# A local-attention block on one core: second normalisation folded, first one moved to ScalarE, maxima read from the query stack

## What was changed

The second normalisation is folded into the second layer. With m the mean of a row and r its reciprocal root, r(x2 - m) @ S is r times (x2 @ S'), where S' is the sign matrix less its column means. So PE transposes `x2` itself, the multiplication by r (`rs2`, now two columns) is done when the product is added to `x2`, and the sign matrix is centred once: PE sums it over ones (`sum_signs`) at the end of slot 0, and DVE subtracts (`centre_signs`).

The first normalisation moves from DVE to ACT, as x*r + (-m*r) with r and -m*r as per-partition operands. POOL makes -m*r with two more instructions. ACT does it in even slots between exponential 6 and the copy `u`, where odd slots had the bf16 copy of the queries. `stats1` moves forward on DVE, behind `normalise`.

`q_16` and `q_max` go: `max_scores` reads the upper half-words of the `q_hi` rows in `q_stack`, at a step of two bf16 elements, and waits for the stack's DMAs. SP issues all six of them early in an even slot. On PE, `sum_bias` stands before the third maxima of slot 2; on POOL, `add_biases` stands behind the first masking in slot 3.

```diff
@@ sync
-            def set_q_max(b, p):
...
-                wait(sp, mx_filled, MXG * (2 * g - 2))
-                sp.wait_ge(q_16_done, g + 1)
-                for c in range(C):
-                    sp.dma_start(q_max[64 * c:64 * c + DK, :, 2 * P * (g % 2):2 * P * (g % 2 + 1)],
-                                 q_16[:, c, :]).then_inc(q_max_set[i], 16)
@@ sync, slot
                 if part["xr"]:
                     load_xr(*part["xr"])
+                if part["k"]:
+                    for c in range(C):
+                        stack_q(*part["k"], c)
                 if part["ks"]:
                     stack_k(*part["ks"])
...
                 if part["k"]:
-                    set_q_max(*part["k"])
-                    stack_q(*part["k"], 0)
                     set_k_max(*part["k"])
-                    stack_q(*part["k"], 1)
@@ gpsimd
                 g.tensor_tensor(rs1[:, :], ve1[:, :], half[:, :], ALU.pow).then_inc(rs1_done, 1)
+                g.tensor_scalar(nm1[:, :], mv1[:, :, 0], -1.0, None, ALU.mult).then_inc(nm1_done, 1)
+                pool.wait_ge(rs1_done, n + 1)
+                pool.wait_ge(nm1_done, n + 1)
+                g.tensor_tensor(nmr1[:, :], nm1[:, :], rs1[:, :], ALU.mult).then_inc(nmr1_done, 1)
@@ gpsimd, slot
-                if part["op"]:
+                if part["op"] and t != 3:
                     add_biases(*part["op"])
...
                     mask_probs(*now, 0)
+                if part["op"] and t == 3:
+                    add_biases(*part["op"])
@@ scalar
+            def norm1(b, p):
+
+                i, _ = halves(p)
+                n = PAIRS * b + p
+                act.wait_ge(nmr1_done, n + 1)
+
+                wait(act, t1_filled, n)
+                for j in range(2):
+                    last = a.activation(xn[:, j], xs[:, i, j], ACT.Identity, bias=nmr1[:, j:j + 1], scale=rs1[:, j:j + 1])
+                last.then_inc(xn_done, 1)
@@ scalar, slot
-                if part["tqv"]:
-                    q_16_part(*part["tqv"])
+                if part["ln"]:
+                    norm1(*part["ln"])
@@ vector, slot
-                if part["ff"]:
-                    norm2(*part["ff"])
...
                     normalise(*part["op"])
+                if part["ln"]:
+                    stats1(*part["ln"])
...
                     dve.wait_ge(ff_filled, TILES * bb + tt + 1)
-                    v.tensor_tensor(x2[:, i], ga[:, 0:D], x2[:, i], ALU.add).then_inc(y_done, 1)
+                    dve.wait_ge(rs2_done, TILES * bb + tt + 1)
+                    v.scalar_tensor_tensor(x2[:, i], ga[:, 0:D], rs2[:, i:i + 1], x2[:, i], ALU.mult, ALU.add).then_inc(y_done, 1)
...
-                if part["ln"]:
-                    norm1(*part["ln"])
...
+                if now and (b, t) == (0, 0):
+                    centre_signs()
+            def centre_signs():
+
+                dve.wait_ge(sign_filled, 1)
+                for c in range(C):
+                    last = v.scalar_tensor_tensor(w_sign[:, c, :], ga[:, 0:D], -1.0 / D, w_sign[:, c, :].bitcast(F32),
+                                                  ALU.mult, ALU.add)
+                last.then_inc(w_sign_done, 1)
@@ tensor
+            q_16 = q_stack[:, :, :].bitcast(BF16).rearrange("p h (q w) -> p h q w", w=2)[:, :, :, 1]
...
-                    pe.wait_ge(q_max_set[g % 2], 32 * (g // 2 + 1))
+                    pe.wait_ge(q_stacked[t // 2 % 2], 96 * (PAIRS // 2 * b + t // 4 + 1))
...
-                                      q_max[64 * rg:64 * rg + DK, h, aq:aq + QB],
+                                      q_16[64 * rg:64 * rg + DK, h, at:at + QB],
...
-                pe.wait_ge(xn2_done, n + 1)
+                pe.wait_ge(x2_done, n + 1)
...
-                    last = nc.tensor.transpose(gb[:, P * c:P * (c + 1)], xn2[:, P * c:P * (c + 1)], ident[:, :])
+                    last = nc.tensor.transpose(gb[:, P * c:P * (c + 1)], x2[:, t % 2, P * c:P * (c + 1)], ident[:, :])
...
+            def sum_signs():
+
+                pe.wait_ge(v_done, 3)
+                for c in range(C):
+                    last = mm(ga[:, 0:D], ones[:, :], w_sign[:, c, :].bitcast(F32), start=c == 0, stop=c == C - 1)
+                last.then_inc(sign_filled, 1)
@@ tensor, slot
+                if now and t == 2:
+                    sum_bias(b)
                 if mx:
                     max_scores(*mx, 2)
...
-                if now and t == 2:
-                    sum_bias(b)
                 if op:
                     out_proj(*op)
+                if now and (b, t) == (0, 0):
+                    sum_signs()
```

More of the change, by code:

```diff
@@ L86, in build @@
         rs1 = sb("rs1", [P, 2])
+        nm1 = sb("nm1", [P, 2])
+        nmr1 = sb("nmr1", [P, 2])
         xn = sb("xn", [P, 2, D])
@@ L125, in build @@
         ve2 = sb("ve2", [P, 1])
-        rs2 = sb("rs2", [P, 1])
-        xn2 = sb("xn2", [P, D])
+        rs2 = sb("rs2", [P, 2])
         t2_hi = sb("t2_hi", [P, C, P], F32R)
@@ L166, in build @@
         bn1_done, mv1_done, ve1_done, rs1_done, xn_done = map(sem, ("bn1_done", "mv1_done", "ve1_done", "rs1_done", "xn_done"))
+        nm1_done, nmr1_done = sem("nm1_done"), sem("nmr1_done")
         t1_filled, xt_hi_done, xt_lo_done = map(sem, ("t1_filled", "xt_hi_done", "xt_lo_done"))
-        q_filled, q_hi_done, q_16_done, q_lo_done = map(sem, ("q_filled", "q_hi_done", "q_16_done", "q_lo_done"))
+        q_filled, q_hi_done, q_lo_done = map(sem, ("q_filled", "q_hi_done", "q_lo_done"))
         k_filled, k_hi_done, k_16_done, k_lo_done = map(sem, ("k_filled", "k_hi_done", "k_16_done", "k_lo_done"))
@@ L183, in build @@
         op_filled, xb_done, x2_done, bn2_done, mv2_done = map(sem, ("op_filled", "xb_done", "x2_done", "bn2_done", "mv2_done"))
-        ve2_done, rs2_done, xn2_done = map(sem, ("ve2_done", "rs2_done", "xn2_done"))
+        ve2_done, rs2_done, sign_filled = map(sem, ("ve2_done", "rs2_done", "sign_filled"))
         t2_filled, t2_hi_done, t2_lo_done = map(sem, ("t2_filled", "t2_hi_done", "t2_lo_done"))
@@ L331, in _ @@
             load_x(0, 2)
-            set_q_max(0, 0)
             for c in range(C):
@@ L342, in _ @@
             load_x(0, 3)
-            set_q_max(0, 1)
             for c in range(C):
@@ L433, in rsqrt2 @@
                 pool.wait_ge(ve2_done, n + 1)
-                g.tensor_tensor(rs2[:, :], ve2[:, :], half[:, 0:1], ALU.pow).then_inc(rs2_done, 1)
+                g.tensor_tensor(rs2[:, t % 2:t % 2 + 1], ve2[:, :], half[:, 0:1], ALU.pow).then_inc(rs2_done, 1)
             def slot(b, t):
@@ L499, in k_part @@
                 last.then_inc(k_hi_done, 1)
-            def q_16_part(b, p):
-                g = PAIRS * b + p
-                act.wait_ge(q_hi_done, g + 1)
-                a.activation(q_16[:, :, :], q_hi[:, :, :].bitcast(F32), ACT.Copy).then_inc(q_16_done, 1)
             def k_16_part(b, p):
@@ L600, in _ @@
             w_part("q")
+            for p in range(2):
+                norm1(0, p)
             xt_part(0, 0, sc_bank[0])
@@ L608, in _ @@
                 q_part(0, p)
-                q_16_part(0, p)
                 v_part(0, p, ga)
@@ L612, in _ @@
                 k_16_part(0, p)
+            norm1(0, 2)
             xt_part(0, 2, pv_bank)
@@ L616, in _ @@
             q_part(0, 2)
-            q_16_part(0, 2)
             v_part(0, 2, ga)
@@ L641, in stats1 @@
                 last.then_inc(mv1_done, 1)
-            def norm1(b, p):
-                i, _ = halves(p)
-                n = PAIRS * b + p
-                dve.wait_ge(rs1_done, n + 1)
-                wait(dve, t1_filled, n)
-                for j in range(2):
-                    last = v.scalar_tensor_tensor(xn[:, j], xs[:, i, j], mv1[:, j, 0:1],
-                                                  rs1[:, j:j + 1].broadcast_to([P, D]), ALU.subtract, ALU.mult)
-                last.then_inc(xn_done, 1)
-            def norm2(b, t):
-                i, _ = halves(t)
-                n = TILES * b + t
-                dve.wait_ge(rs2_done, n + 1)
-                wait(dve, t2_filled, n)
-                v.scalar_tensor_tensor(xn2[:, :], x2[:, i], mv2[:, 0:1], rs2[:, :].broadcast_to([P, D]),
-                                       ALU.subtract, ALU.mult).then_inc(xn2_done, 1)
             def xt_part(b, p, bank=gc):
@@ L750, in slot @@
                     row_max(*part["mx"], 1)
-                if part["ln"]:
-                    stats1(*part["ln"])
                 if part["op"]:
@@ L786, in slot @@
                     dve.wait_ge(bn2_done, n + 1)
-                    wait(dve, xn2_done, n)
+                    wait(dve, ve2_done, n)
                     v.bn_aggr(mv2[:, :], st2[:, :]).then_inc(mv2_done, 1)
+                if now and (b, t) == (0, 0):
+                    centre_signs()
             def split_w(i, n):
@@ L807, in _ @@
             xt_part(0, 1, sc_bank[1])
-            norm1(0, 2)
             q_part(0, 1)
@@ L1029, in second_layer @@
                 pe.wait_ge(t2_lo_done, n + 1)
+                if n == 0:
```

(1 more changed line is left out.)

8 lines of the change are left out of this document (removed).

## The computation

```python
x = L0_attn_x                                   # (8, 1024, 256), float32
x = x + attn(layernorm(x))                      # 16 heads of 16, key j seen by query i if i-128 <= j <= i
x = x + layernorm(x) @ sign(weight).T           # the second layer

def layernorm(x):  return (x - mean(x)) / sqrt(var(x) + 1e-5)
def attn(x):
    q, k, v = x @ Wq.T + bq, x @ Wk.T + bk, x @ Wv.T + bv
    scores  = where(mask, q @ k.T * 0.25, -10000.)
    ctx     = (softmax(scores) + 1e-9) @ v
    return ctx @ Wo.T + bo
```

## The kernel as it stood

| | before |
|---|---|
| three runs | 894.11, 903.35, 905.56 us; median 903.35 |
| profiled execution | 896.96 us, of it the span in the trace 895.2 us |
| granted TensorE clock, mean | 0.926 of 2.4 GHz |
| PE / weight loads busy | 744.8 / 617.3 us (83% / 69%) |
| DVE, ACT, POOL busy | 638.8, 484.2, 453.1 us (71%, 54%, 51%) |
| chain that ended last | PE 48%, DVE 32%, issue 11%, POOL 3%, ACT 2% |

### Its profile

How to read it: one execution, slowest core, us unless ns; L and a number is a source line. 1 busy time by engine, 2 the same in 40 slices (tenths; PEclk the granted TensorE clock), 3 DMA queues, 4 the chain that set the end, 5 groups by cost and what they waited for, 6 DMA issues and landing times.

```text
span 895.2 us, 31506 instructions
## 1 busy us (share of the span) xinstructions
PE 744.8 (83%) x13072; PEld 617.3 (69%) x13072; DVE 638.8 (71%) x1171; ACT 484.2 (54%) x1029; POOL 453.1 (51%) x582
## 2 busy tenths in 40 slices
PE   2668888888898888889888888988888898888874
PEld 1657777767777777667776677777776687776663
DVE  7565767778777677877778687776877866776643
ACT  1346655546656455665556466565656555455630
POOL 7235455556536445554546465465545544545641
PEclk9788999889999899999999899999999988899995
DMA  3787656566567476664557754665667734677310
GB/s 100 104 100 106 100 95 116 98 114 99 105 100 109 82 117 115 102 111 85 102 108 107 110 104 99 94 112 89 112 114 120 108 74 93 95 105 106 67 37 18
DMA packets 104190, 87.94 MB, mean 98 GB/s; under 512 B 11441, under 2 KB 104049, under 8 KB 104049
## 3 DMA queue, kind: packets, MB, share of 16 engines
q1 hardware_dynamic: 102112, 84.49, 57.6%
q10 hardware_dynamic: 1936, 1.45, 0.5%
HBM read 18.22 MB, written 8.39 MB: 30 GB/s over the span
## 4 chain that ended last, share of the span: by engine, by line
PE 48%; DVE 32%; issue 11%; POOL 3%; ACT 2%; SPq 2%; DMA 1%; DVEq 0%; POOLq 0%; ACTq 0%
PE gc L837 16%; DVE nmax L694 9%; PE sc L965 9%; PE pv L983 8%; PE ga L837 7%; DVE xn L651 6%; PE mx L924 2%; POOL rs L434 2%; DVE st L635 2%; PE mx L931 2%; PE ga L994 2%; PE gb L1006 2%; DVE st L785 2%; DVE k_lo L682 2%; ACT k_hi L498 2%
## 5 line engine op out<-in xcount | busy, mean ns | idle before, releaser
L536 ACT ACTIVATE prob<-sc 128x512 f32<-128x512 f32 x448 | 263.5, 595 | 223.8 <-PE sc L965 220.1
L965 PE MATMUL sc<-q_stack,k_stack 128*128 128x256 f32 (+1 forms) x1024 | 229.4, 316 | 14.0 <-ACT prob L536 11.0
L694 DVE TENSOR_REDUCE nmax<-mx 128x6 f32<-128x960 f32 x188 | 194.7, 1036 | 5.4 <-PE mx L931 4.2
L965 PEld LDWEIGHTS sc<-q_stack,k_stack 128*128 128x128 f32 x1024 | 159.0, 197 | 52.4 <-issue 30.3
L419 POOL TENSOR_SCALAR_AFFINE_SELECT prob<-prob 128x1024 f32<-128x1024 f32 x128 | 154.9, 1210 | 0.0
L983 PE MATMUL pv<-prob,v_ones 128*32 128x128 f32 x3840 | 150.6, 285 | 0.1
L432 POOL TENSOR_SCALAR ve<-mv 128x1 f32<-128x1 f32 x64 | 14.0, 219 | 261.7 <-DVE mv L789 261.7
L661 DVE SCALAR_TENSOR_TENSOR xn<-x,mv,rs 128x256 f32<-128x256 f32 x64 | 81.4, 1272 | 63.4 <-POOL rs L434 63.4
L416 POOL TENSOR_SCALAR_AFFINE_SELECT prob<-prob 128x1024 f32<-128x1024 f32 x112 | 122.8, 1096 | 7.5 <-ACT prob L536 7.5
L983 PEld LDWEIGHTS pv<-prob,v_ones 128*32 128x32 f32 x3840 | 95.9, 112 | 27.7 <-issue 4.2
L674 DVE SCALAR_TENSOR_TENSOR q_lo<-gc,bq,q_hi 128x256 fp32r<-128x256 f32 x64 | 28.0, 480 | 83.1 <-ACT q_hi L487 83.1
(11 more groups left out here) (136 smaller groups left out, 1572.1 us busy)
## 6 DMA issues: line engine op xcount, KB each, us to landing
q_stack<-q_hi SPq DMA_DIRECT2D x128, 128.0 KB, 3.8
k_stack<-k_hi SPq DMA_DIRECT2D x128, 128.0 KB, 4.6
xs<-x SPq DMA_DIRECT2D x32, 256.0 KB, 4.4
q_stack<-q_lo SPq DMA_DIRECT2D x64, 128.0 KB, 4.6
k_stack<-k_lo SPq DMA_DIRECT2D x64, 128.0 KB, 4.8
xr<-x SPq DMA_DIRECT2D x64, 128.0 KB, 2.1
out<-x SPq DMA_DIRECT2D x64, 128.0 KB, 3.4
q_max<-q SPq DMA_DIRECT2D x64, 64.0 KB
```

The lines of the kernel that those rows point to most:

```text
L536: a.activation(prob[:, own:nxt + 1:nxt - own, 2 * f:2 * f + 2, :], sc, ACT.Exp, scale=SCALE).then_inc(exp_done, 1)
L694: v.tensor_reduce(nmax[:, n % 2, :].rearrange("p (r h) -> p r h", r=C)[:, :, h0:h0 + m], banks[:, :, 0:WIN * m].rearrange("p r (h k) -> p ...
L965: last = mm(sc_bank[f % 2][:, 2 * P * j:2 * P * j + q], k_stack[:, h, ak:ak + P], q_stack[:, h % HB, P * t:P * t + q], start=True, stop=True)
```

## Timing with the edit

Faster: a run takes 9.4% less time than it did.

The changed kernel takes **815.6 us** (median of four runs, 813.6 to 822.4) beside 903.9 us for the kernel before in the same job; the ratio is 0.906, with an interval of 0.899 to 0.913. The prediction said 814 us, 797 to 845. The profiled execution is the slowest of the four: 822.4 us, span 820.6.

The account below looks back on a forecast made before the run. PE was taken as the bound, 85 us of work a batch. Terms of -64.3 us in batches 1 to 6 and smaller ones elsewhere totalled -85.0: span 810.2, 812 with surroundings, plus 2 gave 814 us, range 797 to 845.

Parts of the forecast that it names:

- The wait for `xn`: PE's wait for the second normalisation in 24 odd slots of batches 1 to 6 goes entirely: -42.4 us.
- for `cx`: PE's wait for `cx` before the bias projection goes, in batches 1 to 6: -6.3 us.
- the maxima: PE's wait for row maxima goes in odd slots, -7.1 us, and in slot 2, filled by the bias sum, -3.2.
- ACT's pair: Two normalisation instructions behind exponential 6 lengthen PE's wait for exponential 7 to 1.3 us in 24 odd slots: +23.5 us.
- Weight loads at a step: PE's weight loads of every second half-word cost 0 more; upper end 28 us.
- the addition with r: DVE's addition from PSUM with a per-partition scalar takes 480 ns and is not on the path.
- the stack's DMAs covered: SP's six DMAs per pair land at 8.8 us, needed at 12 in the next slot: covered by 3 us.
- The slow clock: In batches 1 to 6 less idle time leaves one clock fall a batch, 1.5 us each: -28.8 us.
- Rival 1: The clock falls stay because ACT's new wait precedes odd-slot transposes; 28.8 us not won, 843 us; chance 0.17.
- Batch 7 with the closing slots: Late window -7 us; in closing slots PE's transposition follows `x2` sooner, 2.1 us four times, -8.4.
- Rival 1's rule: Transposes do not count as clock activity; with twelve after an odd slot's new wait, most falls would stay.
- The signs: Listed trace checks on PE's work, slot lengths, waits, load spacing and clock; odd slots over 13 us would mean wrong.

Follow-up runs that it names:

- u1_norm1_dve: The changed kernel with the first normalisation back on DVE; 798.8 us, ratio 0.882 to the kernel before.
- u2_bf16_copy: The changed kernel with ACT's bf16 copy of the queries and its two DMAs per pair restored; 819.8 us, ratio 0.905 to the kernel before.
- f1_fold_alone: The kernel before the change with only the fold of the second normalisation added; 794.3 us, ratio 0.882.
- v1: The changed kernel with ACT's pair for the first normalisation moved ahead of exponential 6; 768.7 us, ratio 0.849 to the kernel before.
- w1: v1 with the pair split, one instruction on each side of exponential 6; 783.3 us.
- x1: w1 with one small unused ACT copy added behind exponential 6 to lengthen the wait; 789.0 us.

## Looking back

### Why the prediction was right, and where not

**The total** came out within 1.6 us, and that is luck in good part. The terms were right in the amounts of all waits and wrong in one large term, the clock; that was offset by smaller ones and by which execution was profiled. In batches 1 to 6 I had -64.3 us and the trace has -55.8.

- *The wait for `xn`, -42.4, for `cx`, -6.3, the maxima, -7.1 and -3.2:* right. The maxima's wait went from 20.1 to 10.1 us, where I had 9.8. A further 4 us of small waits that I had not listed went too. But I had the wait for `cx` go with the fold, since DVE comes 1.3 us sooner. With the fold alone it stays, at 8.6 us (10.6 in u1_norm1_dve): it goes when the first normalisation leaves DVE.
- *ACT's pair, +23.5:* right, +23.4 measured. Its price was a little low (two instructions in 0.98 us for my 0.97, but each 590 ns).
- *Weight loads at a step, 0; the addition with r, 480 ns; the stack's DMAs covered:* right. PE waits for no DMA in the window. u2_bf16_copy shows the part to be neutral to within what the runs can tell.
- *The slow clock, -28.8:* this is the step that failed. The clock's mean went from 0.94 to 0.95, so the loss, worked out as the prediction did it, went from 0.06 x 630.1 = 37.8 us to 0.05 x 574.3 = 28.7: 9 won, not 28.8. "I take one fall in a batch" met 17 falls in 24 odd slots. I had argued from the idle time of a slot as a whole (2.2 us, and then 1.4), and had not set it beside the length of the single wait that I put in myself. The runs show what I lacked: of waits at the start of the odd slots, none up to 1.11 us brought a fall, those of 1.18 to 1.31 three, and those of 1.27 to 1.40 seventeen. Rival 1 had the wait and the place right. It gave 843, because it let all 37.8 us stay; the falls stayed, but were shorter, 16 with some 76 us at 1.2 GHz before and 17 with 57 now.
- *What offset it:* PE's busy time fell by another 7 us at the full clock: a slot t = 5 without a fall has 11.93 us of it where the earlier trace rows have 12.24. In f1_fold_alone it is 11.86 with the old ACT order, so it goes with the two waits that the fold removed inside the slot, 0.15 to 0.2 us each. Batch 7 with the closing slots gave 16.6 us, not 15.4, while batch 0 gave 4.5, not 6, and the start lost 2.3, not 1.7.
- *Rival 1's rule* of the Trainium skill (TensorE: Matmul & The Clock Gate, Part 4: PE-mode transpose), that transposes are no activity for the clock, does not decide here: v1, w1 and x1 have the same twelve transposes behind the wait in odd slots, and in their profiled executions 0 of 72 fell.
- *The median:* over the profiled pair the change is -74.6 us, not the -85.0 of the sum. (Its terms in fact add up to -84.0, 1 us off.) The profiled execution, at 822.4 us, is thus 10 us above the 812 worked out for it. I had put the median 2 us above the profiled execution; it lies 6.8 below, because that execution was the slowest of the four. Nothing in the working stands behind these 8.8 us.
- *The signs:* even slots of 10.0 us, maxima waiting in three even slots of four and in no odd one, and PE waiting for no stack DMA came as named. PE's work of 86 to 87 us a batch (88.7) and a clock above 0.97 (0.95) did not. One sign of being wrong was met: odd slots do take over 13 us at the full clock (13.2 and, with t = 3, 13.5). It was set against the prediction's own terms, by which a slot t = 5 comes to 14.5 - 1.5 - 0.4 + 0.97 = 13.6 us.

**What the prediction did not ask** was what each part gives alone. Its own terms said it: of the waits the fold was to bring -42.4, -7.1 and -6.3, the bias sum's place -3.2, and the pair on ACT +23.5. By them the fold alone is faster than the whole. The runs bear this out: 794.3 against 815.6, where the pair's position cost the wait and, through it, the clock. Only the share of `cx` belonged to the pair's leaving DVE, and the maxima of slot 2 do wait with the fold alone (24 times, not 18).

### What to carry to other kernels

Price each half of a change by itself: here one half gave 110 us and the other, as placed, took back 21. Work that moves to an engine with time to spare must go into that engine's gap, not behind the instruction that the critical engine waits for: the same two ACT instructions cost 47 us on one side of an exponential and nothing that PE waits for on the other. And where the clock falls at some waits, cost a wait by its length and what the clock adds: from 1.11 to 1.40 us the waits were 7 us in the window and the falls, in the executions profiled, 23.
